# GpSimd makes all drive tiles but the first two of a selective-scan kernel

**Trace summary.** One profiled execution on the slowest core, in us unless ns is written; L12 is line 12 of the kernel. 1 busy time (PEld: TensorE's weight loads), 2 busy tenths in 40 slices (PEclk: granted clock), 3 DMA queues, 4 the chain that ended last, 5 costly groups with the idle time before them and its releaser, 6 DMA issues.

```text
span 232.1 us, 1632 instructions; the slowest of 8 cores (225.8 to 232.1 us)
## 1 busy us (share of the span) xinstructions
PE 146.5 (63%) x346; PEld 59.4 (26%) x346; DVE 201.7 (87%) x328; ACT 115.5 (50%) x156; POOL 142.8 (62%) x100
## 2 busy tenths in 40 slices
PE   8799998369989600968300090005757675998895
PEld 3243343103234200123200060001111121433574
DVE  2567889995689999999999999999999999999520
ACT  2406370775973257875657611874333343433181
POOL 1006089789872499999966946895854776580000
PEclk9859999955999955575555557555997999799999
DMA  5870697003249995000081519970000000000001
GB/s 107 232 209 16 118 314 292 0 3 109 84 128 216 336 394 205 0 0 11 18 278 66 180 21 250 351 261 24 0 0 3 0 0 0 0 0 1 0 0 48
DMA packets 16814, 24.81 MB, mean 107 GB/s; under 512 B 2210, under 2 KB 5924, under 8 KB 16804
## 3 DMA queue, kind: packets, MB, share of 16 engines
q1 hardware_dynamic: 16804, 24.71, 35.5%
HBM read 24.18 MB, written 0.52 MB: 106 GB/s over the span
## 4 chain that ended last, share of the span: by engine, by line
DVE 39%; issue 20%; PE 19%; POOL 9%; DMA 5%; ACT 4%; SPq 2%; DVEq 0%; POOLq 0%
DVE da_ps L655 9%; POOL drive L262 9%; DVE drive L262 9%; DVE da_ps L630 9%; DMA brep<-bc_scratch 3%; DVE dtu L614 3%; PE a L846 2%; DVE span_decay L637 2%; DMA keep_c<-in_keep 2%; DVE drive L664 2%; PE a L888 2%; PE b L879 2%; ACT da_ps L451 1%; PE y L859 1%; PE da_ps L1020 1%
## 5 line engine op out<-in xcount | busy, mean ns | idle before, releaser
L262 POOL TENSOR_TENSOR drive<-dtu,brep 128x512 f32<-128x512 f32 (+1 forms) x83 | 138.0, 1687 | 47.4 <-DVE da_ps L630 22.2
L630 DVE SCALAR_TENSOR_TENSOR da_ps<-da_ps,drive 128x512 f32<-128x512 f32 (+1 forms) x64 | 60.0, 970 | 5.6 <-ACT da_ps L451 4.5
L451 ACT ACTIVATE da_ps<-dt_pair,a_c 128x1024 f32<-128x1024 f32 x32 | 35.5, 1114 | 29.6 <-DVE da_ps L630 28.9
L655 DVE TENSOR_TENSOR_SCAN da_ps<-da_ps,carry,drive 128x512 f32<-128x512 f32 x32 | 40.7, 1272 | 0.0
L902 PE MATMUL y<-drive,ident 128*128 128x512 f32 x32 | 20.8, 759 | 29.0 <-DVE drive L664 29.0
L451 ACT ACTIVATE da_ps<-dt_own,a_c 128x512 f32<-128x512 f32 x32 | 21.9, 690 | 33.1 <-DVE drive L664 33.0
L451 ACT ACTIVATE da_ps<-dt_first,a_c 128x512 f32<-128x512 f32 x32 | 20.7, 679 | 18.9 <-DVE da_ps L630 15.3
L262 DVE TENSOR_TENSOR drive<-dtu,brep 128x1024 f32<-128x1024 f32 (+1 forms) x11 | 23.0, 2092 | 0.0
L902 PE MATMUL c<-drive,ident 128*128 128x512 f32 x32 | 18.5, 677 | 5.2 <-DVE drive L664 5.2
L664 DVE TENSOR_TENSOR drive<-da_ps,brep 128x512 f32<-128x512 f32 x32 | 21.3, 667 | 0.0
L888 PE MATMUL a<-u,wx 128*32 128x512 f32 x8 | 7.2, 1060 | 20.2 <-ACT u L400 20.2
(11 more groups left out here) (188 smaller groups left out, 231.0 us busy)
## 6 DMA issues: line engine op xcount, KB each, us to landing
brep<-bc_scratch SPq DMA_DIRECT2D x40, 512.0 KB, 9.1
x_in<-in_x SPq DMA_DIRECT2D x4, 256.0 KB, 5.2
convw<-in_convw_t SPq DMA_DIRECT2D x1, 512.0 KB, 5.9
w<-in_w_t SPq DMA_DIRECT2D x2, 256.0 KB
win<-in_win_t SPq DMA_DIRECT2D x1, 256.0 KB, 4.6
wdt<-in_wdt_t SPq DMA_DIRECT2D x1, 256.0 KB, 3.5
wmod_sb<-in_wmod SPq DMA_DIRECT2D x1, 256.0 KB, 8.3
bc_scratch<-bc_sb SPq DMA_DIRECT2D x4, 64.0 KB, 1.6
```

Source lines behind the costliest of these rows:

```text
L262: eng.tensor_tensor(drive[:, q % RING, 0:n_chunks * CH].rearrange("p (c t) -> p c t", c=n_chunks), dtu[:, first:first + n_chunks, half, :] ...
L451: act.activation(decay_place(ph, i).rearrange("p c t -> p (c t)"), decay_time(ph, half), ACT.Exp, scale=a_c[:, i:i + 1]).then_inc(S["da_re ...
L630: dve.scalar_tensor_tensor(da, da, 1.0, drive[:, q % RING, 0:PHASES[ph][1] * CH], ALU.mult, ALU.mult, accum_out=part[:, ph, i:i + 1]).then ...
L655: dve.tensor_tensor_scan(da, da, drive[:, q % RING, 0:CH], carry[:, i:i + 1], ALU.mult, ALU.add).then_inc(S["scan_done"], 1)
```

**Timings so far.**

| what | us |
| --- | --- |
| time, median of 3 runs (234.69 to 235.07) | 234.74 |
| the profiled execution's own time | 234.36 |
| its span on the slowest core (core 2) | 232.1 |
| VectorE busy | 201.7 |
| GpSimd busy | 142.8 |
| GpSimd drives, 83 of them | 138.0 |
| VectorE drives made from the spread B in SBUF, 11 of them | 23.0 |

**Reference program.**

```
u  = silu(causal_conv4(h @ W_in_x));  BC = u @ W_x.T;  Bm, Cm = split(BC)
dt = softplus(u @ W_dt.T + b_dt);     A = -exp(A_log)
dA = exp(dt * A)                      # per token, channel and state
dBu = dt * Bm * u                     # the "drive", same shape
s  = dA * s + dBu                     # over the tokens, from zero
y  = sum over states of Cm * s, then y + D * u, * silu(z), @ W_out.T
x  = x + ga * y;  then layer norm, modulation, two layers with gelu, x + gb * (...)
```

**Change tried.** The table of the tiles whose drive VectorE makes, one tuple for each phase, is cut to the first two tiles of the first chunk. The tiles 14 and 31 of the first chunk, eight of the pair and tile 11 of the own chunk go to GpSimd, in their order. The counts that all waits use are worked out from the table.

```diff
-DVE_DRIVES = ((0, 1, 14, 31), (2, 4, 6, 12, 14, 20, 22, 30), (11,))
+DVE_DRIVES = ((0, 1), (), ())
 AHEAD = (2, 1, 2)
```

**Effect.** Slower: a run takes 2.5% more time than it did.

The kernel after takes 240.66 us (median of 4 runs, 239.90 to 242.88), against 234.91 us for the kernel before measured beside it: a ratio of 1.0253, interval [1.0167, 1.034]. That is 5.75 us slower, outside the range that was given. Each time here is the median of all runs of a kernel; a ratio is taken from its fast runs alone, without those in which one die's cores showed a lower granted clock and ran longer.

A forecast was written before the change was run, and what follows sets the result against it. The prediction took GpSimd's 32 drives to bound the pair's stage and VectorE the own chunk: plus 1.5 us, minus 1.3 us, sum plus 0.2 us, with a little for new waits, so 235.1 us, range 232.8 to 238.0.

The forecast's parts named there:

- the limit of the pair's stage: Pair's stage: VectorE sheds 18.3 us of drives, GpSimd becomes the limit; last reduction ends at 157.9, 1.5 us later.
- GpSimd's drives: Pair's stage: GpSimd makes 32 drives instead of 24, at 2.35 us each, 75.2 us.
- the interference: Pair's stage: an estimated 2 us added to GpSimd's drives for the interference from VectorE that stays.
- The later start: Before the pair: GpSimd also makes the first chunk's tile 31 drive, so the pair starts 0.6 us later.
- The saving in the own chunk: Own chunk, where VectorE is the limit: its one drive leaves the path, minus 1.3 us.
- The bad end: Pair's stage: each GpSimd drive keeps the 2.67 us mean of the first fifteen, 85.5 us; some 242 us in all.
- The good end: GpSimd runs undisturbed at 2.35 us and starts on time; pair ends near 155.5, own saving comes whole: 232.6 us.

The follow-up runs named there:

- a kernel with the whole hold: The kernel after, with the own chunk's two dtu products written as plain tensor_tensor of dt and u, without the keep column: 240.77 us, ratio 1.0219.

**Why the prediction was wrong.**

The cause of the measured loss: while the pair of chunks was reduced, GpSimd's drives kept VectorE's products with two inputs in SBUF waiting, one of them above all. This was the own chunk's first dtu (dt times u, which the drives of that chunk need). It took 13.09 us in place of 2.26 us, because it was held until GpSimd had filled every free buffer of the ring of six that takes the drives. Before the change VectorE was the slower engine, the ring had no free buffer at that moment, and the wait was over when the running drive ended; with all of the pair's drives on GpSimd, VectorE waited for each drive, and five further drives went ahead of the product. With GpSimd made to wait for this product once, it took 3.89 us, the pair's stage (from its first drive to the own chunk's first scan) shrank from 83.5 to 80.0 us, against 77.6 us before the change, and the kernel took 238.33 us. On the same chip a kernel with the whole hold took 240.77 us and the kernel before 235.82 us. So about half of the loss went with this one hold. That the rest came from waits of the other products is read from the traces, not tested.

Point by point:

- The prediction said that the limit of the pair's stage would pass from VectorE to GpSimd. That was right for the first 36 us only. VectorE waited about 1.0 us a tile for drives, and still stood 2.5 us ahead of the kernel before at tile 14, the fifteenth of the pair's 32. After the held product VectorE was behind and had no idle time to the end of the stage, while GpSimd, said to be the limit, waited 6.1 us for it.
- It said that GpSimd's drives would take 2.35 us each, 75.2 us for 32 of them. That was right: they had a mean of 2.38 us and, as each overlaps the next by 0.05 us in the records, filled 74.7 us. On those alone, with the last reduction of 1.4 us behind them, the stage would have ended about 76.1 us after the first drive, ahead of the 77.6 us before.
- The step that failed is the interference: "an estimated 2 us for the interference that stays". It charged only GpSimd, for the VectorE products that cut in between two of its drives, and left out what GpSimd's row does to VectorE. With it the stage came to 78.6 us (75.2 + 2 + 1.4); it took 83.5 us. From tile 14 to the first scan VectorE lost 8.4 us against the kernel before: the two dtu products took 10.8 us more, the gate product (L695) 2.0 us more and the first half's carry product 1.0 us more, one product of span decays 1.2 us less, and the drives that went away there gave back 4.6 us; that is 8.0 of the 8.4 us.
- The later start was foreseen as 0.6 us and came as 0.9 us: the suffix sums (a scan over dt on VectorE) took 3.23 us in place of 2.29 us, behind the drive of the first chunk's tile 31 that had moved to GpSimd, and from GpSimd's drive of tile 30 to the pair's first drive it was 5.95 in place of 5.00 us.
- The saving in the own chunk was put at 1.3 us and came as 0.4 us. The drive was worth its 1.3 us (with it left on VectorE the chunk took 76.6 in place of 75.3 us). But the small carry product between the first two scans takes 1.01 us in place of 0.16 us. GpSimd was making drives at this point in both kernels; before, the product happened to be issued 0.06 us ahead of the end of one (157.56 against 157.62), now it comes about 1 us ahead (164.78 against 165.76).
- In sum 0.9 + 5.9 - 0.4 is 6.4 us by the profiled executions; the timed runs show 5.75 us.

The bad end that was named, each drive at a mean of 2.67 us and some 242 us, came near the time by luck only: the drives kept their length, and the time was lost in products of another engine. The good end, a pair that ends near 155.5 us, comes to 155.3 by its own terms (78.73 + 75.2 + 1.4); nothing hangs on it.

Which products can be held is as the Trainium skill has it (page "SBUF — State Buffer", section "Who interferes with whom": a VectorE instruction with two SBUF inputs contends with a GpSimd instruction that reads SBUF; one with at most one SBUF input does not, unless it runs in a mode that uses two ports). The trace agrees: the dt copy, with one of its inputs in PSUM, took 0.68 us during a drive, and the reductions 1.23 us. The gates' in-place product (L692), with its one input in SBUF, took 1.93 us and ended 0.15 us after a drive did; whether the exception applies to it no run here tests. The same page's summary says that the second of the two to issue blocks until the first finishes. The measurement differs here, and decides: the product that was issued at 115.99 us was passed by five further drives, each of which began after it.

What stays open: why GpSimd's next drive won at each end against this one product. The own chunk's second dtu, of the same form and size, got in at the first end in the same execution (1.37 us), and so did the full drives that VectorE made before the change while GpSimd was at work. The same product written as a plain product of two inputs was held alike (13.08 us), and so was the same product issued 0.3 us ahead of the running drive's end in place of 1.0 us (12.38 us, to the same end). That the next drive had been free to start for long does not explain it: in the kernel with the pause the second dtu got in ahead of a drive that had had its buffer for 10.8 us. In that kernel, on one core of eight, the first product too got in at the first end (1.60 us), from the same 1.05 us ahead of it. A VectorE drive placed into GpSimd's row was not tried.

**What to carry to other kernels.**

Before work moves from VectorE to GpSimd, list what VectorE still does with two inputs in SBUF while GpSimd runs. Price each such product, as its bad case, by how long GpSimd can run without a stop: its free ring buffers times one of its instructions, not one instruction. A VectorE that is the slower engine keeps the ring full, and GpSimd then stops soon; once GpSimd is the slower one, the buffers lie free and the possible hold is at its longest. A wait that makes GpSimd pause for the one product that matters cost 0.63 us here and gave 3.5 us in the stage.

**What was not expected of the hardware.**

- The hold of this product scales with the buffers: 13.09 us with six, 8.49 us with four, 6.20 us with three, which is 2.3 us, one drive from start to start, for each. It ends 0.55 us after the last drive of GpSimd's row. The stage does not shrink as much: 83.5, 82.1 and 82.1 us.
- Tiny products wait for the end of a drive as large ones do, and those seen got in at the first end: the carry product of 16 columns took 1.01 us when issued 1 us ahead of that end, and 0.16 us when issued 0.06 us ahead of it.
